# Carrying an unapplied layer normalisation through a linear layer, with reordered engine programs

**Profiler page.** The page is one execution under the profiler, slowest core; times in us unless marked ns, Lnnn a source line. Parts: engine busy times, 40 slices in busy tenths (PEclk is TensorE's granted clock), DMA queues, the critical chain, the costliest instruction groups (busy, mean ns, idle before and its releaser), DMA issues.

```text
span 131.4 us, 2490 instructions; the slowest of 8 cores (129.6 to 131.4 us)
## 1 busy us (share of the span) xinstructions
PE 117.5 (89%) x806; PEld 105.5 (80%) x806; DVE 97.0 (74%) x301; ACT 68.5 (52%) x194; POOL 55.9 (43%) x84
## 2 busy tenths in 40 slices
PE   4998899999898979899999999999799997789910
PEld 4978678996788969899999989998689765559900
DVE  0369997799568439799697969989869972883382
ACT  3439756938774245907492840424665842510252
POOL 7766230932200025545677989399970200000000
PEclk9999999999999999999999999999999999996896
DMA  4999800000000000000001300000000000000004
GB/s 125 185 302 309 291 12 2 7 0 0 2 0 5 0 0 5 0 0 2 5 0 49 116 0 0 0 5 0 2 0 0 2 5 0 0 0 0 0 0 160
DMA packets 2478, 5.23 MB, mean 40 GB/s; under 512 B 288, under 2 KB 928, under 8 KB 2464
## 3 DMA queue, kind: packets, MB, share of 16 engines
q1 hardware_dynamic: 2160, 4.40, 11.5%
q0 software_dynamic: 160, 0.52, 1.3%
q10 hardware_dynamic: 144, 0.13, 0.3%
HBM read 4.53 MB, written 0.52 MB: 38 GB/s over the span
## 4 chain that ended last, share of the span: by engine, by line
PE 67%; DVE 15%; DMA 5%; ACT 4%; issue 4%; SPq 1%; DVEq 0%
PE ps L1118 15%; PE ps L1307 11%; PE ps L1356 11%; PE ps L1321 11%; PE ps L1140 7%; DMA adj_sb<-in_adj 5%; PE ps L1477 3%; DVE stats L858 2%; PE ps L1465 2%; DVE compared L813 2%; PE ps L1252 2%; SPq L361 1%; DVE addend L917 1%; DVE X L898 1%; DVE cols L795 1%
## 5 line engine op out<-in xcount | busy, mean ns | idle before, releaser
L444 POOL TENSOR_TENSOR gL<-g,gH 128x256 fp32r<-128x256 f32 x21 | 16.0, 790 | 9.6 <-ACT gH L530 9.5
L1307 PE MATMUL ps<-gH,BTH 128*128 128x256 f32 x128 | 17.4, 287 | 0.4 <-ACT gH L530 0.4
L530 ACT ACTIVATE gH<-g 128x256 fp32r<-128x256 f32 x28 | 10.7, 414 | 12.6 <-DVE g L923 12.1
L1321 PE MATMUL ps<-gL,BTH 128*128 128x256 f32 x128 | 16.7, 283 | 0.0
L1307 PEld LDWEIGHTS ps<-gH,BTH 128*128 128x128 f32 x128 | 16.1, 191 | 0.7 <-ACT gH L530 0.5
L1321 PEld LDWEIGHTS ps<-gL,BTH 128*128 128x128 f32 x128 | 16.0, 191 | 0.1
L923 DVE SCALAR_TENSOR_TENSOR g<-ps,cols,addend 128x256 f32<-128x256 f32 x28 | 12.0, 478 | 4.6 <-PE ps L1321 4.2
L917 DVE SCALAR_TENSOR_TENSOR addend<-g,cols,ps 128x256 f32<-128x256 f32 x32 | 13.2, 469 | 0.6 <-ACT g L530 0.6
L1356 PE MATMUL ps<-QH,TH 128*128 128x256 f32 (+1 forms) x40 | 11.3, 283 | 0.7 <-DVE addend L917 0.4
L436 POOL TENSOR_TENSOR QL<-Q,QH 128x256 fp32r<-128x256 f32 (+1 forms) x5 | 3.4, 676 | 19.8 <-ACT Q L530 19.8
L1140 PE MATMUL ps<-BTH 128*128 128x512 f32 x44 | 11.4, 397 | 0.0
(11 more groups left out here) (270 smaller groups left out, 314.7 us busy)
## 6 DMA issues: line engine op xcount, KB each, us to landing
adj_sb<-in_adj SPq DMA_DIRECT2D x4, 256.0 KB, 6.3
x<-in_x SPq DMA_DIRECT2D x1, 512.0 KB, 9.3
nv<-in_nv_pack SPq DMA_DIRECT2D x1, 512.0 KB, 9.9
l_pack<-in_l_pack SPq DMA_DIRECT2D x1, 512.0 KB, 10.0
x_pack<-in_x_pack SPq DMA_DIRECT2D x1, 384.5 KB, 3.3
x_pack<-in_x_pack SPq DMA_DIRECT2D x1, 256.0 KB, 6.8
w_pack<-in_w_pack SPq DMA_DIRECT2D x1, 256.0 KB, 8.6
out_x<-X SPq DMA_DIRECT2D x1, 256.0 KB, 2.4
```

The costliest lines, as they stand in the source:

```text
L444: G.tensor_tensor(gL[new][:, a], g[new][:, a], raw(gH[new][:, a]), ALU.subtract).then_inc(pool_done, 1)
L530: return A.activation(out_, in_, ACT.Copy, **more)
L1307: T.matmul(wide(a), BTH[:, m, block_of(a)], z[:, m], start=m == 0 and a % 2 == 0, stop=False, skip_group_check=True)
L1321: last = T.matmul(wide(a), BTH[:, m, block_of(a)], zl[:, m], start=False, stop=a % 2 == 1 and m == NB - 1, skip_group_check=True)
```

**Starting point.**

| what | before |
| --- | --- |
| median of 3 runs | 134.37 us (134.21 to 135.62) |
| profiled execution, its own time | 133.21 us |
| its span on the slowest core (core 3) | 131.4 us |
| spans of the other cores | 129.6 to 130.1 us |
| granted clock of core 3, mean | 0.979 |
| granted clock of core 3 in 88 to 94, 94 to 102 and 102 to 108 us | 1.00 each |
| PE busy in 94 to 102 us | 7.93 us |
| PE busy | 117.5 us (89%), 806 matmuls |
| VectorE (DVE) busy | 97.0 us (74%) |
| ScalarE (ACT) busy | 68.5 us (52%) |
| GpSimd (POOL) busy | 55.9 us (43%) |
| share of the chain that ended last: PE, DVE, DMA, ACT | 67%, 15%, 5%, 4% |

**Computes.**

```python
def _layernorm(x, axis=-1, eps=1e-05):
    m = jnp.mean(x, axis=axis, keepdims=True)
    v = jnp.var(x, axis=axis, keepdims=True)
    return (x - m) / jnp.sqrt(v + eps)
...
def _L1_gnn_ref(x, adj_mx, alpha_train, w, d, fc_in_w, fc_in_b, vt):
    x0 = jax.lax.stop_gradient(x)
    h = jnp.einsum('bnd,ed->bne', x, fc_in_w) + fc_in_b
    alph = jax.nn.sigmoid(alpha_train)[:, None]
    w_eff = w * jnp.clip(d, 0.0, 1.0) @ w.T
    dt = 1.0 / 8
    def euler_step(h, _):
        ax = jnp.einsum('nm,bmd->bnd', adj_mx, h)
        f = alph * 0.5 * (ax - h) + h @ w_eff - h + x0
        return (h + dt * f, None)
    h, _ = jax.lax.scan(euler_step, h, None, length=8)
    return h
...
def _L2_gnn_ref(x, support0, support1, node_vec1, node_vec2, W, b):
    # _conv(x, adj) = x * rowsum(adj); both supports are adj
    adaptive = softmax(relu(node_vec1 @ node_vec2), axis=1)
    outputs = [x]
    for adj in (support0, support1, adaptive):
        x1 = _conv(x, adj)
        outputs += [x1, _conv(x1, adj)]
    return jnp.concatenate(outputs, axis=2) @ W + b
...
# x: 16 x 512 x 128, adj: 512 x 512
x = _layernorm(x + _L0_gnn_ref(x, adj, ...))   # two graph convolutions with relu
x = _layernorm(x + _L1_gnn_ref(x, adj, ...))   # eight Euler steps
x = _layernorm(x + _L2_gnn_ref(x, adj, adj, ...))
x = _layernorm(x + _L3_gnn_ref(x, ..., adj, src, dst))   # attention over 256 edges
```

**Change tried.** Layer norm 1 is no longer applied. The transposes take F itself, and the product with the centred weights is taken of F, so that it is larger than before by the standard deviation of the row. The bias, formerly folded into the weights through a 1 added to the input, is multiplied by that deviation on ScalarE (std, into X) and added in PSUM by one matmul with the identity for each block and batch (bias). Layer norm 2 divides the factor out again; its constant becomes 1e-5 times the variance of before plus 1e-5 (noise), which VectorE adds to the variance. The filler matmuls awake.2 are gone, awake.3 has 7 in place of 16 ahead of the gather. Beside this the orders of all engines differ from the loads to the second step: the load of the edges' ends comes earlier, chk stands behind n1hi.0, rank.0 ahead of z2, q.2 between the halves of g.1, and soft.0 behind the next step's work on ScalarE and VectorE; some PSUM banks change with them.

```diff
 ORDER = {
-    "tensor": """awake.0.13 loop.0 z.0 bt.0 bt.1 awake.0.2 z.1 bt.2 v bt.3 loop.1 chk n1hi.0 rrow n1hi.1 n1mid n1low n1lo.0
-        n1lo.1 pw0 sv.6 pair2.0 pw1 pair2.1 neigh2 sv.5 q.0 sv.4 pw2 sv.3 awake.1.1 t1.0 t1.1 q.1 g0.0 sv.2 g0.1
-        t1.2 t1.3 sv.1 g0.2 g0.3 hia sv.0 hib g.1.0 lo.7 g.1.1 q.2 soft.0 hi.6 lo.6 q.3 hi.5 soft.1 g.2.0 lo.5 g.2.1
-        hi.4 edges lo.4 q.4 turn hi.3 g.3.0 lo.3 g.3.1 hi.2 lo.2 weights hi.1 g.4.0 lo.1 g.4.1 picked hi.0 lo.0
-        awake.2.15 t2.0 l2.0 t2.1 l2.1 l2.2 l2.3 awake.3.16 score0 gather0 awake.4.2 gather qv.0 score qv.1
-        awake.4.6 spread turnsum awake.3.3 share base.0 base.1 wout base.2 base.3 awake.5.1 scatter""",
+    "tensor": """awake.0.13 loop.0 z.0 bt.0 bt.1 awake.0.2 z.1 bt.2 v bt.3 loop.1 n1hi.0 rrow chk n1hi.1 n1mid n1low n1lo.0
+        n1lo.1 pw0 sv.6 pair2.0 pw1 pair2.1 neigh2 sv.5 q.0 pw2 sv.4 awake.1.1 t1.0 t1.1 sv.3 q.1 g0.0 sv.2 t1.2
+        t1.3 g0.1 sv.1 g0.2 g0.3 hia hib sv.0 lo.7 g.1.0 q.2 g.1.1 soft.0 hi.6 lo.6 q.3 hi.5 soft.1 g.2.0 lo.5 g.2.1
+        hi.4 edges lo.4 q.4 turn hi.3 g.3.0 lo.3 g.3.1 hi.2 lo.2 weights hi.1 g.4.0 lo.1 g.4.1 picked hi.0 lo.0 t2.0
+        t2.1 l2.0 t2.2 t2.3 bias.0 l2.1 bias.1 l2.2 bias.2 l2.3 bias.3 awake.3.7 gather0 score0 awake.4.2 gather
+        qv.0 score qv.1 awake.4.6 spread turnsum awake.3.3 share base.0 base.1 wout base.2 base.3 awake.5.1 scatter""",
     "scalar": """w1 xt.0 bh.0 rdiag.0 xt.1 bh.1 z.0 bh.2 bt.0 bt.1 rdiag.1 sig z.1 bt.2 bt.3 rdiag.2 rdiag.3 v vc.1 w2 rrow
-        mean lowt nv h1.0.0 h1.0.1 pw0 sv.6 h1.1.0 h1.1.1 z2 pw1 triple vc.2 vc.3 vc.4 sv.5 q.0 rstd.0.0 sv.4
-        norm.0.0 sv.3 t1.0 t1.1 q.1 rstd.0.1 vc.5 norm.0.1 vc.6 sv.2 vc.7 vc.8 t1.2 t1.3 sv.1 init.0 init.1 init.2
-        init.3 sv.0 first g.7 q.2 soft.0 even.0 g.6 q.3 rowsum.0 g.5 soft.1 edges g.4 even.1 q.4 rowsum.1 g.3
-        rowsum.2 rowsum.3 w_qv g.2 weights g.1 picked rstd.1.0 norm.1.0 t2.0 rstd.1.1 norm.1.1 l2.0 t2.1 l2.1 l2.2
-        l2.3 rstd.2.0 norm.2.0.0 split3.0 norm.2.0.1 split3.1 rstd.2.1 split3.2 rstd.2.2 split3.3 gather.0 qv.0
-        gather.1 qv.1 exp expand wout rstd.3.0 norm.3.0 rstd.3.1 norm.3.1 store""",
-    "vector": """r.0 same.0 r.1 r.2 r.3 bh.3 z.0 same.1 same.2 same.3 z.1 chk alpha order own.0 own.1 h1.0.0 h1.0.1 hlo.0.0
-        h1.1.0 hlo.0.1 h1.1.1 hlo.1.0 hlo.1.1 z2 conv.0 conv.1 y0.0 y0.1 stats.0.0 chain.0.0 conv.2 conv.3 norm.0.0
-        y0.2 y0.3 stats.0.1 chain.0.1 t1.0 t1.1 norm.0.1 t1.2 t1.3 init.0 init.1 rank.0 init.2 init.3 t.7 g.7 soft.0
-        t.6 recip.0 g.6 t.5 rank.1 soft.1 g.5 t.4 recip.1 g.4 t.3 turn g.3 t.2 g.2 t.1 picked weights g.1 login t.0
-        last.0 stats.1.0 chain.1.0 last.1 norm.1.0 stats.1.1 chain.1.1 t2.0 norm.1.1 l2.0 t2.1 l2s.0 l2.1 l2t.0
-        l2s.1 l2t.1 stats.2.0 chain.2.0 l2.2 shift.2.0 l2s.2 l2.3 l2t.2 l2s.3 stats.2.1 l2t.3 chain.2.1 stats.2.2
+        mean lowt nv h1.0.0 h1.0.1 pw0 sv.6 h1.1.0 h1.1.1 vc.2 z2 pw1 triple vc.3 vc.4 sv.5 q.0 rstd.0.0 vc.5 vc.6
+        vc.7 norm.0.0 sv.4 vc.8 t1.0 t1.1 sv.3 rstd.0.1 norm.0.1 init.0 sv.2 t1.2 t1.3 q.1 init.1 sv.1 init.2 init.3
+        sv.0 first g.7 q.2 g.6 q.3 soft.0 even.0 g.5 soft.1 edges g.4 even.1 q.4 rowsum.0 g.3 rowsum.1 rowsum.2 g.2
+        rowsum.3 w_qv weights g.1 picked t2.0 t2.1 std.0 l2.0 t2.2 t2.3 std.1 l2.1 l2.2 l2.3 rstd.2.0 norm.2.0.0
+        split3.0 norm.2.0.1 split3.1 rstd.2.1 split3.2 rstd.2.2 split3.3 gather.0 qv.0 gather.1 qv.1 exp expand wout
+        rstd.3.0 norm.3.0 rstd.3.1 norm.3.1 store""",
+    "vector": """r.0 same.0 r.1 r.2 r.3 bh.3 z.0 same.1 same.2 same.3 z.1 order chk own.0 own.1 h1.0.0 h1.0.1 hlo.0.0 h1.1.0
+        hlo.0.1 h1.1.1 hlo.1.0 hlo.1.1 rank.0 z2 conv.0 conv.1 y0.0 y0.1 stats.0.0 chain.0.0 conv.2 conv.3 norm.0.0
+        y0.2 y0.3 stats.0.1 chain.0.1 t1.0 t1.1 alpha norm.0.1 t1.2 t1.3 init.0 init.1 init.2 init.3 t.7 g.7 t.6
+        soft.0 g.6 t.5 recip.0 rank.1 soft.1 g.5 t.4 recip.1 g.4 t.3 turn g.3 t.2 g.2 t.1 picked weights g.1 login
+        t.0 last.0 stats.1.0 t2.0 t2.1 chain.1.0 last.1 stats.1.1 chain.1.1 l2.0 l2s.0 l2t.0 t2.2 t2.3 l2.1 l2s.1
+        l2t.1 stats.2.0 chain.2.0 l2.2 shift.2.0 l2s.2 l2t.2 l2.3 stats.2.1 chain.2.1 l2s.3 l2t.3 stats.2.2
         chain.2.2 norm.2.1 split3.1 norm.2.2 split3.2 split3.3 gather.0 leaky gather.1 seg part.0 shares expand
         part.1 mix wout stats.3.0 chain.3.0 stats.3.1 shift.3.0 chain.3.1 norm.3.0 shift.3.1 norm.3.1""",
-    "gpsimd": """const const2 nodes w1 xt.0 const3 xt.1 wd negn w2 fc nv apad q.0 q.1 q.2 g.7 g.6 q.3 g.5 l2sum g.4 q.4 rows
+    "gpsimd": """const const2 nodes w1 xt.0 const3 xt.1 wd negn w2 fc nv apad q.0 q.1 g.7 q.2 g.6 q.3 g.5 l2sum g.4 q.4 rows
         g.3 onehot.0 g.2 onehot.1 g.1 weights onehot.2 onehot.3 s1 split3.0""",
...
         PAIR2_BANK = (2, 3, 6, 7)
-        Q_BANK = (5, 6, 3, 3, 3)
-
-        SV_BANK = (2, 7, 0, 0, 0, 4, 5)
+        Q_BANK = (5, 1, 3, 3, 3)
+
+        SV_BANK = (2, 0, 0, 0, 0, 4, 5)
         L2_BANK = (4, 0, 4, 0), (6, 7, 2, 6)
 
 
-        SCALAR_CHUNKS = {(0, 0): (2, 3), (0, 1): (6, 7), (1, 0): (2, 3), (1, 1): (6, 7), (2, 0): (0, 1, 2, 3), (2, 1): (),
...
-        AWAKE = ((3, "ones", 0), (2, "loop2", NB - 1), (4, "t.0", NB - 1), (3, "t2_lo.1", 1), (1, "l2_s.3", 0),
...
-            for what in ("xT0", "adj0", "adj1", "xT1", "adj2", "adj3", "w", "w2", "x", "nv", "ends", "l2", "l3"):
+            for what in ("xT0", "adj0", "adj1", "xT1", "adj2", "adj3", "w", "w2", "ends", "x", "nv", "l2", "l3"):
...
-                gp.wait_ge(dve_done, dve[f"h1_lo.{GB - 1}.1", 0])
+                gp.wait_ge(dve_done, dve["rank.0", 0])
...
-            def t2(h):
-                for j in range(2):
-                    ac.wait_ge(pe_done, pe[f"t2.{h}", j])
-                    copy(TH[:, :, block_of(2 * h + j)], turned(j), bias=1.0).then_inc(act_done, 1)
+            def t2(a):
+                ac.wait_ge(pe_done, pe[f"t2.{a}", 0])
+                copy(TH[:, :, block_of(a)], turned(a % 2)).then_inc(act_done, 1)
+
+            def std(h):
+
+                mine = group_of(1, h)
+                ac.wait_ge(dve_done, dve[f"moments.1.{h}", 0])
+                ac.wait_ge(pool_done, pool["ones", 0])
+                A.activation(logs[:, mine], moments[:, mine, 1], ACT.Ln, bias=eps_1).then_inc(act_done, 1)
+                ac.wait_ge(act_done, act[f"ln1.{h}", 0])
+                A.activation(stds[:, mine], logs[:, mine], ACT.Exp, scale=0.5).then_inc(act_done, 1)
+                arrived(ac, "l2")
+                ac.wait_ge(act_done, act[f"std.{h}", 0])
+                for a in GROUPS[1][h]:
+                    for b in range(GB):
+                        c = a * GB + b
+                        ins = copy(X[:, a, b, :], b_l2, scale=stds[:, c:c + 1])
+                    ins.then_inc(act_done, 1)
...
+                mine = group_of(i, h)
+                if i == 2:
+                    link(ins)
+                    ins = V.tensor_tensor(moments[:, mine, 1], moments[:, mine, 1], noise[:, mine], ALU.add)
                 done(ins)
+                if i == 1:
+                    dv.wait_ge(dve_done, dve[f"moments.1.{h}", 0])
+                    done(V.tensor_scalar(noise[:, mine], moments[:, mine, 1], 1e-5, 1e-5, ALU.add, ALU.mult))
...
-                if i < 2:
+                if i == 0:
...
-                link(V.scalar_tensor_tensor(w_sum[:, 4, :], ps[:, 2, 0:D], -1.0 / D, w_sum[:, 4, :], ALU.mult, ALU.add))
-                done(V.scalar_tensor_tensor(w_sum[:, 2, :], b_l2[:, :], 1.0 / D, w_sum[:, 2, :], ALU.mult, ALU.add))
+                done(V.scalar_tensor_tensor(w_sum[:, 4, :], ps[:, 2, 0:D], -1.0 / D, w_sum[:, 4, :], ALU.mult, ALU.add))
...
-            def t2(h):
-                for j in range(2):
-                    mine = block_of(2 * h + j)
-                    dv.wait_ge(act_done, act[f"t2_hi.{h}", j])
-                    done(V.scalar_tensor_tensor(TL[:, :, mine], turned(j), 1.0, raw(TH[:, :, mine]), ALU.add, ALU.subtract))
+            def t2(a):
+                dv.wait_ge(act_done, act[f"t2_hi.{a}", 0])
+                done(V.tensor_tensor(TL[:, :, block_of(a)], turned(a % 2), raw(TH[:, :, block_of(a)]), ALU.subtract))
...
-                elif k == 1:
-                    pt.wait_ge(act_done, act["vc.8", 0])
...
-                    pt.wait_ge(dve_done, dve["loop2", NB - 1])
+                    pt.wait_ge(dve_done, dve["conv2.3", 0])
...
                 pt.wait_ge(pool_done, pool["q_lo.0", 0])
                 if a == 0:
                     pt.wait_ge(act_done, act["sv.5", 0])
-                elif a == 2:
-                    pt.wait_ge(act_done, act["q.1", 0])
                 elif a == 3:
-                    pt.wait_ge(act_done, act["sv.1", 0])
+                    pt.wait_ge(act_done, act["vc.8", 0])
                 pt.wait_ge(dve_done, dve[f"t1_lo.{a}", 0])
                 coefficient_products(0, a)
 
@@ -1384,6 +1387,8 @@
```

(95 more changed lines are left out.)

**Predicted.** A serial chain after the last step was taken to bound the kernel, then VectorE; 2.1 us from the carried normalisation and 1.0 us from the orders sum to 3.1 us, from 134.37 to 131.3 us, range 130.0 to 132.8.

**After the run.** The kernel now needs 3.9% less time.

The changed kernel takes 129.40 us (median of 4 runs, 128.42 to 129.56) against 134.29 us for the kernel before (4 runs), a ratio of 0.961 with a 95% interval of 0.954 to 0.968. A second comparison, on the chip of the last experiments, gave 129.02 against 133.39 us, ratio 0.966 (0.960 to 0.972). So the change is worth 4.4 to 4.9 us, where 3.1 us were forecast. All ratios leave out the few executions in which the cores of one die ran longer at a lower granted clock, as once with the carrying alone (140.42 us) and once with the bias without its factor (137.43 us).

A forecast was written before the change was run, and what follows sets the result against it.

The forecast's parts named there:

- The orders: In the front, TensorE's waits of 0.8 us for Q's copies and 0.4 us for gH mostly go: 1.0 us.
- the earlier orders: Order changes earlier in the kernel were said to give little, as TensorE is busy there.
- the two counted waits: TensorE's waits for the copies of Q behind q.2, 0.8 us, and for gH behind the softmax, 0.4 us.
- The first product of the third layer: After the last step, with statistics and root off the chain, it starts near 90.3 us instead of 93.8, 3.5 us earlier.
- What of it stays: In the third layer VectorE becomes the limit; its last aggregate, before at 105.32 us, starts about 2.1 us earlier.
- the eight bias products: On TensorE in the third layer: about 0.22 us each, 1.8 us in all, but TensorE stays just ahead of VectorE.
- the 1.4 us that the prediction set against the 3.5: VectorE keeps the statistics, loses 1.46 us of normalisation, gains five operations of about 0.1 us; 2.1 us stay.
- The loss of the clock: Behind the last step TensorE's clock halves, doubling the third layer's 7.93 us of matmuls, ending at 139 us; slower: chance 0.03.

The follow-up runs named there:

- the last experiments: One call: changed kernel with the eight scaled bias copies left out, 129.29 us, and the changed kernel unedited a second time, 129.02 us.
- the carrying alone: Changed kernel with the orders, banks and waits up to the last step put back as in the kernel before: 132.16 us, ratio 0.992.
- the bias without its factor: Changed kernel without ScalarE's eight scaled bias copies; the eight identity products stay and take the bias itself: 129.29 us, ratio 0.969.

**Why the prediction was wrong in size.**

**The main cause of the outcome.** The reordering, not the carried normalisation, made most of the gain. With the reordered programs alone, and the normalisation applied as before, the kernel took 130.20 against 133.26 us (ratio 0.979); with the carrying alone 132.16 us (ratio 0.992). In the trace the orders save 3.06 us and the carrying 1.25 us up to the end of the gather, and both together 4.47 us. The prediction said faster, and 131.3 us with a range of 130.0 to 132.8; 129.4 us came, below that range. It gave the orders 1.0 us, 2.1 us too little, and the carrying 2.1 us, 0.85 us too much. The two misses partly cancel, which was luck: with the carrying right the total would have been further off.

**The orders, forecast 1.0 us, measured 2.8 us of time (3.06 us in the trace).** This is the step that failed and that took the time out of the range, and it failed in three terms.

First, only two of TensorE's waits were counted, 0.84 us for the copies of Q and 0.35 us for the high part of g behind the softmax. The kernel before has two more that the diff takes away, for the addend of the first step and for a comparison of VectorE ahead of the first product with the graph. TensorE's timelines of before, core 4 and then core 3, show them:

```profile
41.71 0.35 PE L1356 MATMUL ps<-QH,TH 128*128 128x256 f32 x1 [0.38 <-DVE addend L917]
```

```profile
15.11 0.19 PE L1118 MATMUL ps<-cols,ones 128*1 128x4 f32 x2 [0.44 <-DVE compared L813]
15.23 1.18 PE L1252 MATMUL ps<-BTH,z1H 128*128 128x512 f32 x4
```

The prediction read the swap of q.2 and g.1.1 in the diff and not the swap of lo.7 and g.1.0 beside it, and it said that the earlier orders give little, as TensorE was busy there. It was not all busy: with the reordered programs alone the first product with the graph starts 0.44 us sooner after the last block of the graph (4.77 to 4.33 us), and the way from there to the first step takes 0.27 us less. The timeline of after on core 4 shows the product ahead of the comparison, with no wait in the matmul rows (the weight loads of the two still wait 0.4 and 0.8 us):

```profile
15.18 1.19 PE L1269 MATMUL ps<-BTH,z1H 128*128 128x512 f32 x4
16.21 1.02 PE L1137 MATMUL ps<-r_diag,ones 128*128 128x512 f32 x2
17.16 0.19 PE L1137 MATMUL ps<-cols,ones 128*1 128x4 f32 x2
```

Second, each wait was priced by the idle time in TensorE's matmul rows. That is too low. A row of a product with 256 columns lasts 0.28 us, though the next one starts 0.12 us behind it, as in these rows of before, core 3:

```profile
94.03 0.28 PE L1465 MATMUL ps<-VL,TH 128*128 128x256 f32 x1
94.14 0.28 PE L1465 MATMUL ps<-VH,TL 128*128 128x256 f32 x1
```

So a stop behind such a row looks about 0.16 us shorter than it is. The waits of the weight loads, kernel before, core 3, 10 to 60 us, have the same stops with more time (total us, times, longest):

```profile
PEld ps L1118 <- issue: 2.7, 5, 1.0
PEld ps L1356 <- issue: 1.2, 3, 0.6
...
PEld ps L1307 <- ACT gH L530: 0.5, 1, 0.5
```

The longest are 1.0, 0.6 and 0.5 us, where the matmul rows gave 0.84, 0.38 and 0.35 us. Putting only TensorE's order around the first step back into the changed kernel brought back the first two, and the stretch grew by 1.67 us: near 1.0 and 0.6 together, not 0.84 and 0.38. The wait behind the softmax, 0.5 us, fits the 0.67 us that the orders save between the second step and the third layer; it was not put back alone.

Third, 1.0 of the 1.2 us of the two counted waits were taken; the matmul rows after show neither of them.

**The first product of the third layer, forecast 3.5 us sooner.** Right: 3.48 us with the carrying alone, measured from the second step, since statistics, root and application no longer stand between the last step and the transpose, and 3.43 us of filler went with them. Not all of it is the statistics, though. In the kernel before, VectorE had the normalised block 0 ready at 91.59 us (core 3), and TensorE, in its filler, began to transpose it at 92.43 us:

```profile
90.99 0.60 DVE L886 TENSOR_SCALAR X<-F,moments,rstds 128x128 f32<-128x128 f32 x2
```

```profile
92.43 0.60 PE L1338 MATMUL ps<-ident,X 128*128 128x128 f32 x4
```

So up to 0.8 us, an estimate from these two rows, may be had there by a shorter filler without any carrying. No run tried this.

**What of it stays, forecast 2.1 us.** Too much: 1.25 us stay. From the first product of the third layer to the end of the gather the kernel needs 18.54 us where it needed 16.38. The prediction held VectorE for the limit, laid its work end to end, and said of the eight bias products, 1.8 us, that TensorE stays just ahead. That is the second step that failed: VectorE waits. With the carrying alone its last aggregate of layer norm 2 starts 0.97 us sooner and not 2.1. The other part of the 1.25 us comes from the gather, which ends 1.14 us behind VectorE's last low part where it needed 1.67, with less filler and another order (medians of the cores).

VectorE waits for ScalarE three times in the third layer of the changed kernel, core 4: for the first two sums, as ScalarE makes its scaled copies of the bias ahead of them, and for the root of layer norm 2.

```profile
91.03 0.69 DVE L1044 TENSOR_TENSOR l_sums<-ps,l_sums 128x512 f32<-128x512 f32 x1 [0.28 <-ACT l_sums L530]
94.10 0.69 DVE L1044 TENSOR_TENSOR l_sums<-ps,l_sums 128x512 f32<-128x512 f32 x1 [0.49 <-ACT l_sums L530]
97.87 0.16 DVE L896 SCALAR_TENSOR_TENSOR shift<-moments,rstds 128x4 f32<-128x4 f32 x1 [0.18 <-ACT rstds L706]
```

These are 0.95 us, and one addition took 0.66 us where it took 0.48 before (see the last section): together about the 1.1 us that the last aggregate missed. The wait for the root has TensorE behind it. VectorE makes the low parts of blocks 2 and 3 only behind the sums of block 0; the first of them is ready 5.4 us behind the first product, TensorE waits for it, and then block 2, its bias product (0.44 us) and the squares of block 3 lie in one chain, on which ScalarE waits 1.39 us before it can take the root:

```profile
96.58 0.84 ACT L530 ACTIVATE l_sums<-ps,cols 128x256 f32<-128x256 f32 x2 [1.39 <-PE ps L1475]
97.31 0.29 ACT L703 ACTIVATE logs<-moments,cols 128x4 f32<-128x4 f32 x1
97.64 0.21 ACT L706 ACTIVATE rstds<-logs 128x4 f32<-128x4 f32 x1
```

Without any bias the stretch took 1.01 us less, 17.53 us. The medians of the cores show where: VectorE's first sum starts 0.37 us sooner, the slow addition is 0.18 us shorter, and the bias product of block 2 (0.44 us) is gone. With the products kept and only ScalarE's eight scaled copies gone the stretch took 18.54 us, no less: the first sum started 0.18 us sooner, the addition took 0.18 us more, and VectorE waited 0.74 us for the root in place of 0.18 (core 4). So the bias as a whole costs a microsecond, and taking out the copies alone gains nothing, as TensorE's chain then sets the end. How the microsecond divides between copies, products and the slower addition was not isolated. The other 1.15 us of the longer stretch, 17.53 against 16.38 us, would be what statistics, noise and the later low parts add on VectorE, near the 1.4 us that the prediction set against the 3.5; no run takes these out.

**The loss of the clock, named as the way to a slower kernel.** It did not come: the granted clock is 1.00 on core 4 from 84 to 121 us of the changed kernel, though TensorE waits 0.76 us for the first low part.

**What to carry to other kernels.**

When programs of engines are reordered, list every wait of the engine that bounds the kernel in the touched stretches and match each with the diff before any is left out, and price it by the wait of its weight loads: here 1.0 and 0.6 us, where the matmul rows showed 0.84 and 0.38, and the stretch changed by 1.67 us. When statistics are taken off a path, look at what the engines do in place of waiting: small extra products that fit an engine's total still cost their time if they stand, in order, ahead of the one product that another engine's next decision waits for. A long chain of in-order programs is better read as one chain over all engines than as the sum of the busiest. And before a gain is put down to the work that was taken off a path, look whether the filler beside it was longer than that work: here block 0 had been ready for 0.8 us.

**What was not expected of the hardware.**

The same VectorE addition of the third layer (128x256, both inputs in SBUF, the first of its kind) took 0.66 us in the changed kernel, 0.48 us without the bias and 0.84 us with the bias but no copies (medians), the same on all cores of a run within 0.05 us. GpSimd was running at the same time. Its timeline with the bias but no copies (core 4), in the changed kernel (core 4) and without the bias (core 5), around VectorE's addition at 91.67, 92.28 and 91.03 us:

```profile
91.56 1.57 POOL L497 TENSOR_SCALAR S<-node_row,src_col 128x512 fp32r<-128x512 f32 x1
```

```profile
91.97 1.57 POOL L497 TENSOR_SCALAR S<-node_row,src_col 128x512 fp32r<-128x512 f32 x1
```

```profile
91.12 1.83 POOL L497 TENSOR_SCALAR S<-node_row,src_col 128x512 fp32r<-128x512 f32 x1
```

Where GpSimd's comparison started 0.10 to 0.16 us ahead of the addition, the addition took 0.81 to 0.86 us; 0.3 us ahead, 0.65 to 0.68 us; and another such pair of the run without the bias, 0.4 us ahead, 0.56 us. On all eight cores of these three runs the addition thus ended 0.96 to 0.98 us behind the start of the comparison. A second addition, 1.24 us behind the start of a comparison that was still running, took 0.48 us. Where the addition started first, GpSimd's took 1.83 in place of 1.57 us. The Trainium skill, "SBUF — State Buffer", section "Who interferes with whom", states that a VectorE instruction with two SBUF inputs contends with a GpSimd instruction that reads SBUF, and that the one issued first decides who blocks. The traces agree with who is the slower one. They do not show a block for GpSimd's whole instruction: with the bias but no copies, core 4, the addition ended at 92.53 us, inside GpSimd's 91.56 to 93.13 us, and an addition late in a comparison was not slowed at all. Spans on GpSimd are rough, and no run here isolated this cause.
